# First attention run: the widest tile of the probabilities is scaled by ScalarE, the other three by VectorE

**Profiler page.** One profiled execution on the slowest core, in us unless ns is written; L12 is line 12 of the kernel. 1 busy time (PEld: TensorE's weight loads), 2 busy tenths in 40 slices (PEclk: granted clock), 3 DMA queues, 4 the chain that ended last, 5 costly groups with the idle time before them and its releaser, 6 DMA issues. The chain is left out here.

```text
span 1705.7 us, 26053 instructions
## 1 busy us (share of the span) xinstructions
PE 1545.0 (91%) x8400; PEld 1214.7 (71%) x8400; DVE 1165.3 (68%) x2492; ACT 925.6 (54%) x2012; POOL 707.5 (41%) x686
## 2 busy tenths in 40 slices
PE   5999888969999888899989989889998897999898
PEld 4777678967787788645635547568887786888787
DVE  5888867657887678899979964436566444665633
ACT  5555556755665556575556532246555444565543
POOL 5999853224212323179729860121222332222222
PEclk9999999989999999999999999889999998999999
DMA  4212222111112112050042000011111212111111
GB/s 124 84 52 77 74 93 68 61 54 35 40 49 90 59 66 87 28 199 1 1 154 72 1 7 1 7 49 49 49 34 58 72 37 69 48 43 43 65 59 47
DMA packets 34333, 98.37 MB, mean 58 GB/s; under 512 B 6388, under 2 KB 11256, under 8 KB 32072
## 3 DMA queue, kind: packets, MB, share of 16 engines
q1 hardware_dynamic: 33064, 90.95, 16.0%
q0 software_dynamic: 1184, 6.37, 1.1%
HBM read 96.12 MB, written 1.18 MB: 57 GB/s over the span
## 5 line engine op out<-in xcount | busy, mean ns | idle before, releaser
L919 POOL TENSOR_TENSOR head_low<-head,head_high 128x512 fp32r<-128x512 f32 x64 | 81.7, 1277 | 461.3 <-ACT head_high L909 460.6
L1883 POOL TENSOR_TENSOR experts_low<-experts,experts_high 128x1536 fp32r<-128x1536 f32 (+3 forms) x56 | 128.3, 2292 | 262.0 <-ACT experts_high L1833 137.7
L1275 ACT ACTIVATE probs<-banks,neg_max 128x512 f32<-128x512 f32 (+3 forms) x256 | 131.4, 526 | 148.7 <-DVE neg_max L1183 148.7
L2422 POOL TENSOR_TENSOR rings<-du,bc_rows 128x512 f32<-128x512 f32 x124 | 155.7, 1277 | 20.1 <-DVE banks L2348 13.3
L2348 DVE TENSOR_TENSOR_SCAN banks<-banks,rings 128x512 f32<-128x512 f32 x128 | 155.9, 1219 | 2.3 <-POOL rings L2422 1.1
L1525 DVE SCALAR_TENSOR_TENSOR hidden<-banks,weight,act_out 128x96 f32<-128x96 f32 (+1 forms) x192 | 62.7, 368 | 123.7 <-ACT act_out L1493 123.2
L2140 PE MATMUL banks<-rings,ident 128*128 128x512 f32 x256 | 126.3, 608 | 16.4 <-DVE rings L2371 16.1
L1493 ACT ACTIVATE act_out<-banks 128x256 f32<-128x256 f32 (+2 forms) x112 | 47.4, 423 | 171.8 <-PE banks L225 171.7
L225 PE MATMUL banks<-experts_high,xnT_high 128*128 128x384 f32 (+1 forms) x384 | 138.6, 361 | 0.5 <-PEq L187 0.5
L225 PE MATMUL banks<-xnT_high,head_high 128*128 128x512 f32 x256 | 109.9, 429 | 29.9 <-POOL head_low L919 23.8
L225 PE MATMUL banks<-experts_low,xnT_high 128*128 128x384 f32 (+1 forms) x384 | 136.9, 356 | 0.0
(11 more groups left out here) (302 smaller groups left out, 4734.8 us busy)
## 6 DMA issues: line engine op xcount, KB each, us to landing
head<-in_heads SPq DMA_DIRECT2D x64, 384.0 KB, 3.0
experts<-in_experts SPq DMA_DIRECT2D x16, 1152.0 KB, 5.1
bc_rows<-bc_rows SPq DMA_DIRECT2D x30, 512.0 KB, 6.3
experts<-in_experts SPq DMA_DIRECT2D x16, 768.0 KB, 4.2
values<-in_values SPq DMA_DIRECT2D x32, 256.0 KB, 3.2
coef<-in_spline_coef POOLq DMA_DIRECT2D x8, 768.0 KB, 4.7
idx<-in_lut_idx SPq DMA_DIRECT2D x16, 134.0 KB, 2.1
x<-in_x SPq DMA_DIRECT2D x2, 512.0 KB, 4.4
```

What stands on the lines that cost most here:

```text
L1275: last = nc.scalar.activation(prob_tile(i), score_tile(i), ACT.Exp, bias=neg_max[:, i:i + 1], scale=QK_SCALE, accum_out=row_sum[:, i:i + 1])
L1883: nc.gpsimd.tensor_tensor(parts[gpar][1][:, columns], raw[gpar][:, columns], parts[gpar][0][:, columns].bitcast(FP32), ALU.subtract)\
L2422: nc.gpsimd.tensor_tensor(inflow[:, step % INFLOWS], du[:, c], B_of(n), ALU.mult)\
```

**Old kernel.**

| what | value |
|---|---|
| time, median of 3 (lowest, highest) | 1707.98 us (1707.63, 1716.46) |
| profiled execution | 1707.5 us, span 1705.7 us |
| TensorE / VectorE / ScalarE / GpSimd busy over the span | 91% / 68% / 54% / 41% |
| the heads of the first attention run | about 30 to 230 us of the span |
| busy from 60 to 180 us: TensorE | 36.24 + 37.01 + 36.22 of 120 us |
| the same: VectorE | 33.13 + 33.09 + 33.16 us |
| the same: ScalarE | 22.20 + 23.14 + 20.55 us |
| the same: GpSimd | 37.70 + 36.15 + 37.38 us |

**Task.**

```python
xn = _layernorm(x, axis=-1)
q, k, v = xn @ Wq.T, xn @ Wk.T, xn @ Wv.T     # 16 heads of 128
q, k = _apply_rope(q), _apply_rope(k)         # rotary positions
scores = q @ k.T * HEAD_DIM ** -0.5           # causal
probs = softmax(scores)
y = (probs @ v) @ Wo.T
```

**Change tried.** In the run with `spline`, VectorE's reciprocal signals `sums_inverted`, VectorE scales tiles 2, 1 and 0, and ScalarE, after its exponentials and before its other work of the head, waits for that signal and scales tile 3. TensorE waits for both before it transposes. The other attention runs keep their instructions.

```diff
-    CHAIN_SOFTMAX = 5
+    inverted, wide_ready = m.sig("sums_inverted"), m.sig("wide_ready")
+    CHAIN_SOFTMAX = 4 if spline else 5
...
             pe.wait_ge(probs_ready.sem, probs_ready.at(h + 1))
+            if spline:
+                pe.wait_ge(wide_ready.sem, wide_ready.at(h + 1))
             turn()
...
             dve.wait_ge(exp_ready.sem, exp_ready.at(h + 1))
-            chain.all(nc.vector.reciprocal(row_inv[:], row_sum[:]))
-            for i in (3, 2, 1, 0):
+            if spline:
+                nc.vector.reciprocal(row_inv[:], row_sum[:]).then_inc(inverted.sem, 1)
+                dve.wait_ge(inverted.sem, inverted.at(h + 1))
+            else:
+                chain.all(nc.vector.reciprocal(row_inv[:], row_sum[:]))
+            for i in (2, 1, 0) if spline else (3, 2, 1, 0):
                 last = nc.vector.tensor_scalar(prob_tile(i), prob_tile(i), row_inv[:, i:i + 1], None,
                                                ALU.mult)
...
+        def scale_wide(h):
+
+            act.wait_ge(inverted.sem, inverted.at(h + 1))
+            nc.scalar.activation(prob_tile(3), prob_tile(3), ACT.Copy, scale=row_inv[:, 3:4])\
+              .then_inc(wide_ready.sem, 1)
...
             exponentials(h)
+            if spline:
+                scale_wide(h)
             spread_rest(h + 1)
```

More of the change, by code:

```diff
@@ L1329, in scalar @@
         exponentials(HEADS - 1)
+        if spline:
+            scale_wide(HEADS - 1)
         if ahead and ahead.second_high:
@@ L1369, in close @@
         rope_loaded.close(32)
+        if spline:
+            inverted.close(HEADS)
+            wide_ready.close(HEADS)
         if rotary:
```

**Forecast.** No engine is full; a loop through all of them paces the first attention run's heads. 16 heads x 0.89 = 14 us saved, of which GpSimd's limit allows about 10 us: 1698 us, range 1692.5 to 1705.

**Outcome.** Run time stayed within half a per cent, down by 0.37%.

The changed kernel takes 1703.55 us (median of 20 runs, 1699.54 to 1714.73), where the kernel before took 1711.51 us (median of 20 as well, on the same chip). The ratio is 0.9963, 95% interval 0.9948 to 0.9978: faster, by about 6.3 us (0.0037 x 1711.5), where the prediction had 10 us. The interval runs from 3.8 to 8.9 us, and the plain difference of the two medians, 8.0 us, lies in it. The profiled spans are 1700.4 us and 1705.7 us.

What follows compares the result with a forecast made beforehand.

Steps and rivals of the forecast that it cites:

- the over 0.5%: Outcome class for the whole kernel: faster by over 0.5%, chance 0.60; within 0.5% had 0.35, slower 0.05.
- The tile is worth 0.894 us per head, 14 us in all: VectorE's scaling in the first attention run: losing the widest tile saves 0.894 us per head, 14 us over 16 heads.
- GpSimd takes part of it back: First attention run: GpSimd's squeezable waits, 0.5 to 0.6 us per head plus perhaps 0.15, allow only about 10 us.
- ScalarE's copy fits into its idle time: ScalarE before its first transposes: the added 0.641 us copy delays later copies 0.9 us, fitting the idle 1.91 us.
- TensorE is idle 1.50 us ahead of the transposes, so the full amount leaves the loop: TensorE before a head's transposes: its 1.5 us idle exceeds 0.89 us, so all 0.89 us per head is saved.
- The strongest counter-case: ScalarE's copy, slower beside GpSimd, delays the transposed stores; TensorE waits, each head grows 0.2 us: 1711 us.

**Why the prediction was wrong, and what of it held.**

The main cause, outright: moving the widest tile to ScalarE shortened VectorE's scaling by 0.61 us in each head, and in every second head VectorE then stood 0.48 us longer, in the tiny instruction that negates the row maxima, until a 128x768 add of GpSimd ended. A pair of heads fell from 25.79 to 25.06 us, 0.73 = 2 x 0.61 - 0.49, and over the 16 heads scaling gave 10.0 us and the maxima took 4.3 us back. The kernel gained 6.3 us (ratio 0.9963, interval 0.9948 to 0.9978), where 10 us were forecast; that is 0.37%, and not the over 0.5% that had the largest chance.

- "The tile is worth 0.894 us per head, 14 us in all": mis-sized. It measured 0.61 us per head (2.58 to 1.97 in odd heads, 2.13 to 1.52 in even ones), 10.0 us in all. The mean of 894 ns held the wait for GpSimd's add that was in flight when the scaling began: 0.84 us of 1.12 in the steady odd heads, 0.39 of 0.68 in the even ones. That wait belongs to whatever comes first, and it moved to the 128x384 tile, whose mean rose from 608 to 838 ns. Later in the same trace, where no spline rows are made, the tile took 0.487 us. Beside GpSimd it cost more: behind the add GpSimd's three products and VectorE's tiles overlap, and both were slower there (the products took 0.65, 0.57 and 0.50 us beside the tiles of an odd head, and 0.48 us elsewhere). Where the last of a spline row's six control points is left out, so that GpSimd has no product there, the last two tiles of an odd head took 0.34 and 0.28 us; with the products they took 0.57 and 0.50 us.
- "GpSimd takes part of it back", 4 of the 14 us: the size came out, 4.3 us, but by luck, as the mechanism was another. The prediction let GpSimd run out of time: it counted its idle time and its waits for the head's weights. But GpSimd still waits 0.75 us per pair for them with the change, where it waited 1.2 us. With 3.2 us of its work per pair left out (the products and the add of one control point) a pair gained only 0.96 or 0.50 us more, depending on which part was left out. What took the gain back was the time for which a single GpSimd add holds up a `tensor_scalar` of VectorE. With one control point left out and the adds cut in three, the negated maxima took 0.37 us and not 1.17, although GpSimd worked longer.
- "ScalarE's copy fits into its idle time": right. It took 0.72 us instead of the 0.64 us assumed, started 0.25 us after the exponentials, and ended 0.8 us (even heads) or 1.25 us (odd heads) before VectorE's last tile. With the scaling of that tile left out altogether, a pair took 25.00 instead of 25.06 us. ScalarE's idle time ahead of its first transposed store went from 1.91 to 0.33 us in the odd heads and from 1.46 us to nothing in the even ones; whether more work would still fit was not tried.
- "TensorE is idle 1.50 us ahead of the transposes, so the full amount leaves the loop": failed. The idle time was read in an odd head; in even heads it was 0.74 us, less than the 0.894 us forecast, and it went to nothing. And the full amount left the loop in odd heads only. With the tile moved in the odd heads alone a pair lost 0.57 us (25.79 to 25.22). With it moved in the even heads alone the first steady pair lost 0.15 us (to 25.64), because the maxima of the odd head behind waited 0.48 us longer.
- The strongest counter-case, ScalarE holding up the stores and 1711 us, did not come.

The explanation is shown for the steady heads by two sums. The pair less VectorE's four pieces (maxima and scaling of two heads) is 20.0 us in the kernel before, in the changed one and in four variants, and 20.1 us in two that add a semaphore instruction to VectorE. And the part of a pair that GpSimd works through without a wait, up to the add under which the maxima stand, is 15.35 to 15.57 us in the six kernels with all of that work and whole adds, while the part behind it fell with the odd head's scaling, from 10.26 to 9.65 us with the change. The first account that I made after the result, in which this run of GpSimd sets the pace, named that path rightly, but took it to reach too far: it gave 1.5 to 2.5 us a pair for leaving out a control point ahead of the add, and 0.96 us came, all that the maxima's wait held; beyond it GpSimd itself waited, 2.42 us a pair. What stays open is what an arrangement without any of these waits would bring; none was tried. The last head, with a wait of 1.2 us more in its maxima, was not taken apart.

**What to carry to other kernels.**

Where VectorE and GpSimd work side by side, look at which instruction stands first behind a GpSimd instruction, and compare end times before taking a group's mean as its cost: the wait is booked on the first `tensor_scalar`, and it moves to the next one when that is removed. The same instruction in a stretch without that neighbour's work gives a better price (0.49 us here, for 0.89 booked and 0.61 gained). When a loop gets shorter, look for small instructions of VectorE that now start earlier under the same GpSimd instruction; they can take back much of what was won. Add up the pieces that vary and check that the rest is constant over several kernels: a sum that closes tells more than a busy share. It does not tell what sets the pieces that vary; for that, cut the loop at another engine's instructions as well.

**What the runs showed of the hardware that was not expected.**

- An instruction of VectorE on 128x4 elements took 0.17 us at its shortest and up to 1.36 us under a GpSimd add, and ended within 0.03 us of the add's end where the two were compared. It also took 0.17 us where it started 0.05 us behind the start of a GpSimd product, so at such distances the recorded starts do not tell which of the two goes first:

```profile
107.72 1.39 POOL L398 TENSOR_SCALAR term<-coef,points 128x256 f32<-128x256 f32 x3
107.77 0.17 DVE L1186 TENSOR_SCALAR neg_max<-row_max 128x4 f32<-128x4 f32 x1
```

- Shortening only the even heads made the kernel slower, 1715.26 against 1709.93 us. TensorE was idle 1.97 to 2.01 us in every steady odd head instead of 1.50, and from the second such pair on the granted clock fell to 0.76 over the 7 us that follow, in four pairs in a row; the transposes then took 2.18 to 2.40 instead of 1.31 us and a pair 27.2 instead of 25.6 us. One idle time of 2.01 us earlier in the same run passed without that, so the length of the gap alone does not decide it.
- Halving the trouble in one place need not help: cutting GpSimd's adds in three took 0.80 us from the negated maxima and put 0.72 us on the scalings, by shifting the heads against GpSimd.
